# Exponentials kept in PSUM, output tiles in one bank, and x loaded a tile ahead, in a fused cross-attention and routed feed-forward kernel

## The edit

The exponentials of units 2 and up are written to the PSUM bank `QP` and no longer to `p_exp` in SBUF. The normalisation is one `scalar_tensor_tensor`, which multiplies by the validity column and by the reciprocal row sum; the small product `rscale` is gone. `QP` held every other output tile; now `Ob` holds all of them, `add_out` runs for unit t-4 behind the block transpose of step t (before: for t-5 in front of the normalisation), and TensorE waits for the sum of the preceding unit instead of the one ahead of it. In the last group `x_plus_gated`, `x1`, `x1_stats`, `y` and `late_root` stand at other steps, and x is loaded one tile further ahead.

```diff
@@ -77,7 +77,7 @@
         valid = sb("valid", [P, B])
         negmean, norm_scale = sb("negmean", [P, 2, BH]), sb("norm_scale", [P, 2, BH])
         negmax, rowsum = sb("negmax", [P, BH]), sb("rowsum", [P, BH])
-        rinv, rscale = sb("rinv", [P, BH]), sb("rscale", [P, BH])
+        rinv, row_spare = sb("rinv", [P, BH]), sb("row_spare", [P, BH])
         gate = sb("gate", [P, 2])
         tgate = sb("tgate", [P, 2])
         half_neg = sb("half_neg", [P, BH])
@@ -205,8 +205,8 @@
             "p_hi_done", "a_hi_done", "p_lo_done", "a_lo_done"))
         first_sum_done, small_a_done, exp_done = sem("first_sum_done"), sem("small_a_done"), sem("exp_done")
         bm_done, a_rest_done = sem("bm_done"), sem("a_rest_done")
-        s_done, max_done, rinv_done, rscale_done, norm_done = (sem(n) for n in (
-            "s_done", "max_done", "rinv_done", "rscale_done", "norm_done"))
+        s_done, max_done, rinv_done, norm_done = (sem(n) for n in (
+            "s_done", "max_done", "rinv_done", "norm_done"))
         v_done, v_hi_done, v_lo_done = sem("v_done"), sem("v_hi_done"), sem("v_lo_done")
         o_done, acc_done = sem("o_done"), sem("acc_done")
 
@@ -286,8 +286,9 @@
         def v_bank(t, b):
             return V_bank[b % 2]
 
-        def o_bank(b):
-            return (Ob[:, :], QP[:, :])[b % 2]
+        def exp_at(u):
+
+            return p_exp if isinstance(u, int) and u < EARLY else heads(QP[:, :])
 
         def queries(t):
 
@@ -297,8 +298,8 @@
             return half.rearrange("p h (i r) -> p h i r", i=Q32)
 
 
-        out_bank = [Ob[:, :], QP[:, :], Ob[:, :], Vb[:, :], Ob[:, :], Vb[:, :], Ob[:, :], Vb[:, :]]
-        yT_bank = [QP[:, :], Kb[:, :]] * 3 + [QP[:, :], QP[:, :]]
+        out_bank = [Ob[:, :], Ob[:, :], Ob[:, :], Vb[:, :], Ob[:, :], Vb[:, :], Ob[:, :], Vb[:, :]]
+        yT_bank = [Kb[:, :], QP[:, :]] * 3 + [QP[:, :], QP[:, :]]
         RL = [flat(Sb)[:, k * D:k * D + 2 * RW].rearrange("p (i n) -> p i n", i=2) for k in range(2)]
         base_bank = [flat(Ab)[:, 0:D], flat(Ab)[:, D:2 * D], Ob[:, :], Vb[:, :]]
         hwT_bank = Kb[:, :]
@@ -446,15 +447,16 @@
                         load_bias(g + 1, 1 - q)
                     if first and b > 3 and b < 7:
                         store((R22, R21, R12)[b - 4], JOBS - 1)
-                    if last and b == 0:
+                    if first and b == 7:
                         for j in range(2):
                             sp.dma_start(x_again[:, j, :], x[:, j, :]).then_inc(ld_x2[j], 16)
+                    if last and b == 0:
                         sp.wait_ge(v_done, LAST)
                         sp.dma_start(loraR_raw, loraR).then_inc(ld_lora, 16)
                         sp.dma_start(loraB_raw, lora_B).then_inc(ld_loraB, 16)
-                    if last and b >= 2:
-                        sp.wait_ge(f_u, b - 1)
-                        sp.dma_start(x_again[:, b % 2, :], x[:, b, :]).then_inc(ld_x2[b % 2], 16)
+                    if last and 0 < b < 7:
+                        sp.wait_ge(f_u, b)
+                        sp.dma_start(x_again[:, (b + 1) % 2, :], x[:, b + 1, :]).then_inc(ld_x2[(b + 1) % 2], 16)
                     if last and b == 3:
                         sp.wait_ge(o_done, LAST)
                         sp.dma_start(base_raw[:, :, :], baseT).then_inc(ld_base, 16)
@@ -559,8 +561,8 @@
                 first, last = (isinstance(g, int) and g == n for n in (0, GROUPS - 1))
                 a_remainder(t - 3, (b - 3) % 2)
                 probs_lo(t - 2, b % 2)
-                if last and b >= 5:
-                    late_root(b - 5)
+                if last and b >= 6:
+                    late_root(b - 6)
                 if b < B - 1:
                     bias_and_mask(g, b + 1, q)
                 elif not last:
@@ -614,6 +616,7 @@
                 step(GROUPS - 1, b, 1)
 
             a_remainder(UNITS - 3, 1)
+            late_root(2)
             probs_lo(UNITS - 2, 0)
             late_root(3)
             late_low(5, w_base_lo[:, 3, :], base_raw[:, 3, :], w_base_hi[:, 3, :])
@@ -770,7 +773,7 @@
                 act.wait_ge(max_done, u + 1)
                 reached(act, norm_done, u)
                 for i in range(HU):
-                    last = act.activation(p_exp[:, i, :], s_sb[:, i, :], ACT.Exp, bias=negmax[:, i:i + 1],
+                    last = act.activation(exp_at(u)[:, i, :], s_sb[:, i, :], ACT.Exp, bias=negmax[:, i:i + 1],
                                           accum_out=rowsum[:, i:i + 1])
                 last.then_inc(exp_done, 1)
 
@@ -1120,12 +1123,10 @@
                 dve.wait_ge(exp_done, u + 1)
                 dve.reciprocal(rinv[:, :], rowsum[:, :]).then_inc(rinv_done, 1)
                 dve.wait_ge(rinv_done, u + 1)
-                dve.tensor_tensor(rscale[:, :], rinv[:, :], valid[:, b:b + 1].broadcast_to([P, HU]),
-                                  ALU.mult).then_inc(rscale_done, 1)
-                dve.wait_ge(rscale_done, u + 1)
                 reached(dve, blocks_done, u)
-                scale = rscale[:, :].rearrange("p (b o) -> p b o", o=1).broadcast_to([P, HU, S])
-                dve.tensor_tensor(p_norm[:, :, :], p_exp[:, :, :], scale, ALU.mult).then_inc(norm_done, 1)
+                scale = rinv[:, :].rearrange("p (b o) -> p b o", o=1).broadcast_to([P, HU, S])
+                dve.scalar_tensor_tensor(out=p_norm[:, :, :], in0=exp_at(u)[:, :, :], scalar=valid[:, b:b + 1],
+                                         in1=scale, op0=ALU.mult, op1=ALU.mult).then_inc(norm_done, 1)
 
             def transpose_blocks(u):
                 dve.wait_ge(norm_done, u + 1)
@@ -1140,7 +1141,7 @@
 
             def add_out(u, b):
                 dve.wait_ge(o_done, u + 1)
-                dve.tensor_tensor(acc[:, b, :], o_bank(b), acc[:, b, :], ALU.add).then_inc(acc_done, 1)
+                dve.tensor_tensor(acc[:, b, :], Ob[:, :], acc[:, b, :], ALU.add).then_inc(acc_done, 1)
 
             def x_plus_gated(j):
                 dve.wait_ge(acc_done, LAST - B + j + 1)
@@ -1179,22 +1180,23 @@
             def step(g, b, q):
                 t = B * g + b
                 first, last = (isinstance(g, int) and g == n for n in (0, GROUPS - 1))
-                if first and b == 5:
+                if first and b == 4:
                     dve.wait_ge(hidden_done, B)
                 scores(t)
                 attention_lo(t - 3, (b - 3) % 2)
                 v_evict_lo(t, b)
-                if last and b >= 5:
-                    x1(b - 5)
-                    x1_stats(b - 5)
-                elif not (first and b < 5):
-                    add_out(t - 5, (b - 5) % B)
-                if last and b >= 1:
-                    x_plus_gated(b - 1)
+                if last:
+                    x_plus_gated(b)
                 normalise(t, b)
                 transpose_blocks(t)
-                if last and b >= 5:
-                    y(b - 5)
+                if last and b >= 4:
+                    x1(b - 4)
+                    if b == 6:
+                        y(0)
+                    if b > 4:
+                        x1_stats(b - 5)
+                else:
+                    add_out(t - 4, (b - 4) % B)
 
             plain_first_lo(0)
             context_lo(B11, 0)
@@ -1362,11 +1364,11 @@
                 dve.scalar_tensor_tensor(out=out_ring[j % 2], in0=base_bank[j % BH], scalar=tgate[:, 1:2],
                                          in1=x1b[j % 2], op0=ALU.mult, op1=ALU.add).then_inc(f_out, 1)
 
-            x1(3)
+            y(1)
+            y(2)
             x1_stats(3)
             y_lo(0)
             attention_lo(UNITS - 3, 1)
-            x_plus_gated(7)
             x1(4)
             x1_stats(4)
             y_lo(1)
@@ -1536,16 +1538,14 @@
                     pe.wait_ge(a_lo_done, u + 1)
                     if b == 0:
                         pe.wait_ge(wo_lo_done, HU * (g + 1))
-                    if isinstance(u, int) and u == 1:
-                        pe.wait_ge(first_sum_done, EARLY)
                     if late and b == 3:
                         pe.wait_ge(v_lo_done, UNITS - 1)
-                    elif late and b > 1:
-                        pe.wait_ge(f_x1, b - 1)
+                    elif late and b > 0:
+                        pe.wait_ge(f_x1, b if b < 3 else b - 1)
                     else:
-                        reached(pe, acc_done, u - 1)
+                        reached(pe, acc_done, u)
                 for h in (2 * k, 2 * k + 1):
-                    made = product(out_bank[b] if late else o_bank(b), A_hi[:, b % 2, h, :], A_lo[:, b % 2, h, :],
+                    made = product(out_bank[b] if late else Ob[:, :], A_hi[:, b % 2, h, :], A_lo[:, b % 2, h, :],
                                    o_hi[q][:, h, :], o_lo[q][:, h, :], h == 0, h == HU - 1)
                 if k == 1:
                     made.then_inc(o_done, 1)
@@ -1592,11 +1592,11 @@
             def y_transpose(j):
                 pe.wait_ge(f_y, j + 1)
```

(6 more changed lines are left out.)

## What the kernel has to compute

```python
# B=8 batches, 128 queries, 128 keys, D=512, H=32 heads of DH=128
def xattn(hidden, ctx, mask, bias, ln_weight, w_q, w_k, w_v, w_out):
    x = rmsnorm(hidden, ln_weight)
    h_q, h_k, h_v = heads(x @ w_q.T), heads(ctx @ w_k.T), heads(ctx @ w_v.T)
    score = einsum('bqhd,bkhd->bhqk', h_q, h_k) + bias[None]
    score = where(mask, score, -inf)
    score = where(mask, softmax(score), 0.0)
    attn = einsum('bhqk,bkhd->bqhd', score, h_v).reshape(b, lq, H * DH)
    return hidden + attn @ w_out.T

def ffn(x, base_W, base_b, router_W, router_b, A, B, expert_map):
    base_out = x @ base_W.T + base_b
    probs = softmax(x @ router_W.T + router_b)          # 15 outputs
    topk_p, topk_i = top_k(probs, 8)
    w = topk_p summed by expert_map[topk_i]             # 8 experts
    return base_out + ((x @ A^T) * w) @ B^T * 2.0       # rank 16 each

x = x + tanh(g_xattn) * xattn(layernorm(x), ctx, ...)
x = x + tanh(g_ffn) * ffn(layernorm(x), ...)
```

## Where the time went without the edit

| what | value |
|---|---|
| median of 3 runs | 876.75 us (875.33 to 880.88) |
| the profiled execution: its own time | 884.5 us |
| its span in the profile | 882.3 us |
| mean granted TensorE clock | 0.984 |
| PE / DVE / ACT / POOL busy, us | 847.7 / 699.9 / 494.7 / 496.1 |
| DMA, mean over the span | 243 GB/s |

### One profiled run, no edit

The page is one execution under the profiler, slowest core; times in us unless marked ns, Lnnn a source line. Parts: engine busy times, 40 slices in busy tenths (PEclk is TensorE's granted clock), DMA queues, the critical chain, the costliest instruction groups (busy, mean ns, idle before and its releaser), DMA issues.

```text
span 882.3 us, 13927 instructions
## 1 busy us (share of the span) xinstructions
PE 847.7 (96%) x4212; PEld 712.1 (81%) x4212; DVE 699.9 (79%) x1172; ACT 494.7 (56%) x1185; POOL 496.1 (56%) x352
## 2 busy tenths in 40 slices
PE   7999999999999998889999999999999999987898
PEld 5887888778888887778888888888888888876786
DVE  6888777877766666568888889889988989899664
ACT  6566776666676753456555555555555555546210
POOL 0353534653465532557576776777667666757422
PEclk9999999999999999899999999999999999999799
DMA  8876677579777785987988888898898898884001
GB/s 291 309 280 246 249 276 274 215 294 360 275 299 274 274 309 156 284 270 227 259 230 264 241 249 255 249 259 252 250 257 246 251 260 253 273 262 140 25 25 72
DMA packets 155392, 214.72 MB, mean 243 GB/s; under 512 B 10960, under 2 KB 109392, under 8 KB 154960
## 3 DMA queue, kind: packets, MB, share of 16 engines
q1 hardware_dynamic: 155344, 214.13, 75.6%
HBM read 128.11 MB, written 85.98 MB: 243 GB/s over the span
## 4 chain that ended last, share of the span: by engine, by line
PE 32%; DMA 24%; DVE 24%; ACT 7%; issue 5%; SPq 4%; POOL 1%; DVEq 0%; ACTq 0%; POOLq 0%
DMA pT<-p_rows 11%; DMA p_rows<-p_blocks 10%; DVE p_norm L1128 6%; PE Sb L1417 4%; PE Sb L1418 4%; PE Sb L1419 4%; ACT p_exp L773 4%; SPq L346 4%; DVE unit_out L950 2%; PE Ab L1417 2%; PE Ab L1418 2%; PE Ab L1419 2%; DVE p_blocks L1134 2%; DVE rscale L1123 2%; DMA v_raw<-wv 2%
## 5 line engine op out<-in xcount | busy, mean ns | idle before, releaser
L495 POOL TENSOR_TENSOR w_lo<-w_raw,w_hi 128x1280 fp32r<-128x1280 f32 (+1 forms) x29 | 84.8, 2924 | 122.7 <-ACT w_hi L639 122.7
L544 POOL TENSOR_TENSOR P_hl<-pT,P_hl 128x512 fp32r<-128x512 f32 x64 | 82.8, 1294 | 103.1 <-ACT P_hl L639 103.1
L539 POOL TENSOR_TENSOR a_rest<-small_a,A_hi 128x512 f32<-128x512 f32 x64 | 89.9, 1404 | 47.3 <-ACT small_a L767 47.1
L639 ACT ACTIVATE P_hl<-pT 128x512 fp32r<-128x512 f32 x64 | 40.5, 633 | 124.7 <-DMA pT<-p_rows 124.7
L773 ACT ACTIVATE p_exp<-s_sb,negmax 128x128 f32<-128x128 f32 x256 | 99.0, 389 | 10.2 <-DVE negmax L1105 9.7
L532 POOL TENSOR_TENSOR bm<-bias,maskneg 128x512 f32<-128x512 f32 x64 | 84.1, 1313 | 17.7 <-DVE s_sb L1111 11.9
L1128 DVE TENSOR_TENSOR p_norm<-p_exp,rscale 128x512 f32<-128x512 f32 x64 | 90.2, 1410 | 2.3
L1588 PE MATMUL Ab<-P_hl,V_hi 128*128 128x256 f32 x256 | 65.8, 335 | 17.6 <-POOL P_hl L544 14.4
L639 ACT ACTIVATE A_hi<-Ab 128x512 fp32r<-128x512 f32 x64 | 38.3, 598 | 67.9 <-PE Ab L1589 67.9
L639 ACT ACTIVATE U<-Sb 128x512 f32<-128x512 f32 x90 | 53.6, 600 | 40.5 <-PE Sb L1419 39.9
L639 ACT ACTIVATE w_hi<-w_raw 128x512 fp32r<-128x512 f32 (+2 forms) x67 | 60.2, 903 | 22.5 <-PE Kb L1419 6.7
(11 more groups left out here) (300 smaller groups left out, 2703.2 us busy)
## 6 DMA issues: line engine op xcount, KB each, us to landing
qk_units<-unit_out SPq DMA_DIRECT2D x128, 512.0 KB, 3.3
qk<-qk_units SPq DMA_DIRECT2D x64, 1024.0 KB, 7.3
p_rows<-p_blocks SPq DMA_DIRECT2D x64, 256.0 KB, 2.7
pT<-p_rows SPq DMA_DIRECT2D x256, 64.0 KB, 4.2
w_raw<-wqk SPq DMA_DIRECT2D x31, 512.0 KB, 4.3
v_raw<-wv SPq DMA_DIRECT2D x32, 256.0 KB, 4.8
o_raw<-wo SPq DMA_DIRECT2D x32, 256.0 KB, 4.7
stage<-ctxT SPq DMA_DIRECT2D x8, 256.0 KB, 5.7
```

The source lines that it names most:

```text
L495: pool.tensor_tensor(w_lo[:, n % 2, first:5, :], w_raw[:, n % 2, first:5, :], f32(w_hi[:, n % 2, first:5, :]), ALU.subtract).then_inc(w1_l ...
L539: pool.tensor_tensor(a_rest[:, :, :], small_a[:, :, :], f32(A_hi[:, r, :, :]), ALU.subtract).then_inc(a_rest_done, 1)
L544: pool.tensor_tensor(blocked(P_hl[:, :, 1, :]), queries(pT[:, r, :, :, :]), f32(blocked(P_hl[:, :, 0, :])), ALU.subtract).then_inc(p_lo_do ...
L639: act.activation(dst, src, ACT.Copy).then_inc(done, 1)
```

## Measured

New time over old: 0.9954, so close to no change.

The changed kernel took 876.77 us (median of 20 runs, 872.89 to 880.84), the kernel before 881.01 us (20 runs, 872.98 to 885.81). The ratio is 0.9954, with a 95% interval of 0.9935 to 0.9972: half a per cent faster, less than half of the 10.75 us that were forecast. On a second chip the same kernel took 877.88 us (10 runs) against 885.19 us, a ratio of 0.9931 (0.9901 to 0.9962). The ratios here are the recorded ones; they are not the quotients of the medians beside them and differ from these by up to 0.3% (877.88 to 885.19 us is 0.9917).

The account below looks back on a forecast made before the run. TensorE was taken to bound the steady steps and VectorE to pace the last group's first two windows. Steady steps 0 to 4 us, last-group idle about 5 and clock 3 made about 11 us off: 866 us, range 858 to 875.

Parts of the forecast that it names:

- TensorE is the bound from 400 to 500 us: Steady steps: TensorE busy 99.59 of 100 us at granted clock 1.00, VectorE 84.84, so VectorE savings alone buy almost nothing.
- 0 to 4 us in the steady steps: Steady steps, bound by TensorE: the gain expected there is 0 to 4 us, the idle time left.
- About 1.3 us of VectorE per step, from the PSUM operand: VectorE, each step: normalisation falls from 1.53 us towards 0.65 us with a PSUM operand, and the 0.42 us product goes.
- The moved sum ends about 0.5 us ahead of the output product: Shared output bank: the sum moved behind the block transpose should end about 0.5 us before TensorE's output product starts.
- The rival of 895 us: Normalisation stays near 1.5 us from PSUM, moved sum delays output product 0.5 us in over 50 steps; slower by over 1%: 0.08.
- About 5 of the 9.4 us idle in the last group: Last group, 780 to 840 us: steps fall to TensorE's pace, last probabilities come 1.3 us sooner, saving about 5 us idle.
- the router and final tiles behind stay: End of the kernel, behind the last group: the router and final tiles were expected to stay, with no saving counted.
- The clock's 7 us come back by half, 3 us: Last group: lowered granted clock, 0.91 and 0.74, costs about 1.8 and 5.2 us; half, 3 us, should return.

## Afterwards

### Why the prediction was right in part and wrong in its size

The forecast was 866 us, about 11 us faster; measured were 876.77 against 881.01 us, a ratio of 0.9954 (0.9935 to 0.9972).

**Main cause.** The kernel is faster because VectorE's normalisation, and the small product of 4 columns in front of it, lose less time beside GpSimd's operations, so the probabilities reach TensorE sooner. With nothing but the small product removed, and the normalisation made one operation still reading SBUF, the two fell from 1.95 to 1.06 us a step (in the changed kernel 0.75 us), TensorE's waits for the probabilities in the last seven steps fell from 6.5 to 2.4 us, and the kernel took 873.31 against 884.33 us, a recorded ratio of 0.9849 (0.9802 to 0.9895; the quotient of the medians is 0.9875). It is only half a per cent faster because the change's new order of the last group and the end gives back a good part. Added to the kernel with the single operation, the order alone brought it to 877.57 us on another chip, where the kernel before took 885.19 us, a ratio of 0.9910 (0.9878 to 0.9942). Mended in the changed kernel, with A_lo of unit 61 in front of y of tiles 1 and 2 and with TensorE's first transposition of y behind P times V, it brought the time to 871.81 us, against 877.88 us for the unmended one on the same chip. The intervals of each pair overlap at their edges, so the size of the loss is less sure than its cause: the traces show the delay coming with the order and going without it, by 2.6 us in the one pair and 2.4 to 2.9 us in the other, and the clock was lower with it: its mean over the runs was 0.9895 and 0.9864 without and with the new order, 0.9869 and 0.9910 before and after it was mended. Whether the order lowered the clock or chance did was not tested.

The delay is read in VectorE's timeline of the changed kernel, behind the last block transpose:

```profile
803.43 0.71 DVE L1135 STREAM_TRANSPOSE p_blocks<-p_norm 128x512 f32<-128x512 f32 x1
804.07 0.71 DVE L1157 SCALAR_TENSOR_TENSOR acc<-Vb,tgate,acc 128x512 f32<-128x512 f32 x1
804.70 0.68 DVE L1163 BATCH_NORM_STATS2 bn<-acc 128x6 f32<-128x512 f32 x1
...
805.70 1.21 DVE L1173 TENSOR_SCALAR y_ring<-acc,mv,rstd 128x512 f32<-128x512 f32 x1
807.35 1.49 DVE L1173 TENSOR_SCALAR y_ring<-acc,mv,rstd 128x512 f32<-128x512 f32 x1 [0.44 <-POOL rstd L556]
808.77 0.68 DVE L1163 BATCH_NORM_STATS2 bn<-acc 128x6 f32<-128x512 f32 x1
...
809.77 0.68 DVE L953 TENSOR_TENSOR c_lo<-Kb,c_hi 128x512 fp32r<-128x512 f32 x1
810.37 0.68 DVE L1120 TENSOR_TENSOR A_lo<-Ab,a_rest 128x512 fp32r<-128x512 f32 x1
```

and in that of the kernel before:

```profile
815.83 0.71 DVE L1134 STREAM_TRANSPOSE p_blocks<-p_norm 128x512 f32<-128x512 f32 x1
816.46 0.76 DVE L1172 TENSOR_SCALAR y_ring<-acc,mv,rstd 128x512 f32<-128x512 f32 x1
...
819.53 0.68 DVE L1117 TENSOR_TENSOR A_lo<-Ab,a_rest 128x512 fp32r<-128x512 f32 x1
```

A_lo of unit 61, the correction that P times V of unit 62 waits for, starts 6.2 us after the transpose instead of 3.0: a second y, and the wait for GpSimd's root, now stand in front of it. TensorE stands idle for it, and before that for V of unit 63, whose bank Kb y's first transposition now uses (timeline of TensorE, changed kernel):

```profile
802.01 0.63 PE L1601 MATMUL Kb<-ident,y_ring 128*128 128x128 f32 x4 [3.27 <-DVE V_lo L953]
...
811.30 0.36 PE L1588 MATMUL Ab<-P_hl,V_hi 128*128 128x256 f32 x1 [2.96 <-DVE A_lo L1120]
```

A third new wait comes from the exchange of the banks for y's transpositions: tiles 5 and 6 now use the same one, and tile 6 waits 1.1 us (1.4 us in a second trace) for VectorE to read tile 5. Neither the kernel before nor the one with only the new order has this wait.

**Point by point.**

- "TensorE is the bound from 400 to 500 us": right. Now it is busy 100.00 of 100 us there, and the steps take 7.32 us.
- "0 to 4 us in the steady steps": somewhat low. Units 8 to 56 took 351.4 instead of 357.2 us, 5.8 us less in this pair of traces. TensorE was shown idle for 3.9 us from 400 to 780 us before and not at all now. The count may miss short gaps, as a matmul of 512 columns is shown for 0.39 us while the next can start 0.23 us after it; that this is the rest was not shown.
- "About 1.3 us of VectorE per step, from the PSUM operand": the size was right within 0.1 us (0.78 us of the normalisation and 0.42 us of the small product make 1.2 us), the cause was not. Removing the small product gave 0.89 us of it without PSUM, and the PSUM operand 0.31 us on top. With the exponentials put back in SBUF in the changed kernel the time was 878.86 us, a ratio of 0.9930 (0.9904 to 0.9956), which can't be told from the changed kernel's.
- "The moved sum ends about 0.5 us ahead of the output product": right that it ends ahead, and TensorE has no wait for it from 400 to 780 us; the margin was mis-sized. The forecast's own figures give 0.8 us (565.19 less 1.3 plus 0.65 is 564.54, against 565.36), and in a step of the changed kernel it is 2.3 us, from 683.56 to 685.82:

```profile
682.91 0.65 DVE L1144 TENSOR_TENSOR acc<-Ob,acc 128x512 f32<-128x512 f32 x1
...
685.82 0.39 PE L1410 MATMUL Ob<-o_hi,A_lo 128*128 128x512 f32 x1
```

- The rival of 895 us needed a normalisation near 1.5 us from PSUM; it took 0.751 us. Even with the exponentials back in SBUF (1.14 us) TensorE waited for the sum four times only, 2.3 us in all.
- "About 5 of the 9.4 us idle in the last group": units 56 to 63 took 54.8 instead of 59.5 us, 4.7 us less. The mechanism is the forecast one, the size is near in part by chance. TensorE's wait for the probabilities fell from 6.5 to 1.0 us in these steps, and a new wait of 3.3 us, for the bank of y's first transposition, took some of that back. The steps did not fall to TensorE's pace either: 7.8 us each, against 7.32 in the steady steps.
- **The step that failed:** "the router and final tiles behind stay". The order in front of them was changed, and the end behind unit 63's transpose took 68.7 instead of 65.8 us in the first trace (65.4 us in the second, with the clock higher): P times V of unit 62 starts 7.2 and 6.7 us after that transpose instead of 3.9, and the transposition of y of tile 6 waits 1.1 and 1.4 us. With the order put right the start fell to 4.3 us and the time by 6.1 us. The diff had shown the new places of y, x1 and the statistics and the exchanged banks; the forecast priced none of them.
- "The clock's 7 us come back by half, 3 us": 1.8 us came back in the first trace (0.17 and 0.09 of 20 us lost), 5.2 us in a second trace of the same kernel (0.09 of 20 us). So this term differs from run to run of the same program, and a forecast of it is met or missed by chance.
- The forecast started from the 876.75 us of three runs; over 20 runs the kernel before takes 881.01 us, which by itself moves the forecast by 4.3 us. The failed step stands apart from that: 10.75 us were forecast to come off, and 4.2 us did (7.3 us on the second chip).

The Trainium skill, page "SBUF — State Buffer", section "Who interferes with whom", says that a VectorE instruction with two SBUF inputs contends with a GpSimd instruction that reads SBUF, and that the issue order decides who blocks. The traces agree: the normalisation from SBUF took 0.69 us 20 times and 1.67 to 1.75 us 44 times, the long ones all just behind the start of a GpSimd operation, and with one input in PSUM 0.75 us each time.

**What stays open.** Of the 9.5 us between the first two traces the medians bear out 4.2; a usual run of before may have a shorter loop. How much of the end's loss in time is y's first transposition, how much A_lo's place, how much the exchanged banks and how much the clock was not separated, and no run has the exchanged banks put back alone. With y's first transposition alone moved the kernel took 876.88 us, a ratio of 0.9899 (0.9865 to 0.9932), with both 0.9870.

### What to carry to other kernels

Where VectorE and GpSimd both read SBUF, count VectorE's operations and not only their columns: two in a row let GpSimd start a full operation between them, so fusing a tiny one into its successor can be worth more than moving the operand to PSUM (0.89 against 0.31 us a step here). When an engine gets slack, look at once at what the same change queues in front of the operation that the next engine waits for at the end; a correction that frees a product goes ahead of work that is only due later. And compare kernels whose ends swing with the clock by the starts of single operations, by the time of one step and by length times granted clock, beside the medians.

### What the runs showed of the hardware

- An operation of 128x4 elements took 0.16 us alone and up to 1.33 us when GpSimd was at work. Behind it the next one, of 128x512, took 1.67 to 1.75 us instead of 0.69 in 44 of 64 cases, each time 0.09 to 0.16 us after GpSimd had started its own next operation.
- The blocking goes both ways: GpSimd's o_lo took 1.74 us instead of 1.29 when the normalisation stood in front of it.
- The exponentials took 355 ns each with PSUM as their target and 388 ns with SBUF (means over 400 to 780 us, same shape).
- The granted clock at the end differed between two runs of the same program with the same waits (3.27 us idle before y's first transposition in both): 0.83 and 0.91 in one, 0.91 and 1.00 in the other, over the same two windows of 20 us.
